# Finding each span's first edge with masks and small matmuls, and wider spans, in a graph network's opening

**Trace summary.** The page is one execution under the profiler, slowest core; times in us unless marked ns, Lnnn a source line. Parts: engine busy times, 40 slices in busy tenths (PEclk is TensorE's granted clock), DMA queues, the critical chain, the costliest instruction groups (busy, mean ns, idle before and its releaser), DMA issues. The chain is left out here.

```text
span 1331.6 us, 28651 instructions
## 1 busy us (share of the span) xinstructions
PE 1064.9 (80%) x8805; PEld 1005.5 (76%) x8806; DVE 719.2 (54%) x2052; ACT 553.3 (42%) x1413; POOL 349.1 (26%) x364
## 2 busy tenths in 40 slices
PE   0002469999989989998997999997199999999993
PEld 0002459899879979987996999887199999999993
DVE  0978854556456545645654565433255455455552
ACT  0504124443434424343442434421256566566562
POOL 2382400003101010210101021021144666456521
PEclk9997689999989989998998999996589999999997
DMA  7420020001001010100101010010565555645634
GB/s 214 158 69 16 0 94 3 25 1 40 13 30 31 10 42 1 40 14 29 32 10 42 1 40 12 21 25 20 183 166 156 128 130 134 164 91 144 145 48 120
DMA packets 67290, 87.93 MB, mean 66 GB/s; under 512 B 8992, under 2 KB 58450, under 8 KB 66839
## 3 DMA queue, kind: packets, MB, share of 16 engines
q1 hardware_dynamic: 41074, 54.88, 13.8%
q0 software_dynamic: 26112, 31.71, 11.1%
HBM read 63.87 MB, written 26.67 MB: 68 GB/s over the span
## 5 line engine op out<-in xcount | busy, mean ns | idle before, releaser
L835 PE MATMUL bank<-oh_k,oh_a 128*128 128x125 f16 x1250 | 190.6, 290 | 63.2 <-DVE oh_k L1191 44.1
L196 PE MATMUL bank<-hTh,w_ihh 128*128 128x250 f32 (+1 forms) x624 | 190.4, 305 | 4.8 <-DVE hTl L1427 4.7
L647 POOL DMA_INDIRECT rows_d<-rows,posu x50 | 65.3, 1306 | 486.4 <-DVE posu L1405 429.2
L713 ACT ACTIVATE counts<-bank 128x250 f16<-128x250 f32 (+3 forms) x325 | 121.9, 376 | 167.4 <-PE bank L835 164.6
L835 PEld LDWEIGHTS bank<-oh_k,oh_a 128*128 128x128 f16 x1250 | 115.9, 119 | 91.0 <-DVE oh_k L1191 41.6
L1191 DVE TENSOR_TENSOR oh_a<-iota_rep,a_tab 128x512 f16<-128x512 f16 (+1 forms) x325 | 142.5, 439 | 75.4 <-PE bank L835 57.8
L197 PE MATMUL bank<-hTl,w_ihh 128*128 128x250 f32 (+1 forms) x624 | 175.8, 282 | 0.0
L198 PE MATMUL bank<-hTh,w_ihl 128*128 128x250 f32 (+1 forms) x624 | 175.5, 281 | 0.0
L844 PE MATMUL bank<-counts,xn 128*128 128x250 f16 (+2 forms) x1300 | 172.8, 279 | 3.0 <-issue 2.8
L1901 DVE TENSOR_TENSOR gTl<-bank,gTh 128x256 fp32r<-128x256 f32 x224 | 94.8, 424 | 148.5 <-ACT gTh L1763 141.9
L844 PEld LDWEIGHTS bank<-counts,xn 128*128 128x128 f16 (+1 forms) x1300 | 130.9, 104 | 20.9 <-issue 4.1
(11 more groups left out here) (232 smaller groups left out, 2303.7 us busy)
## 6 DMA issues: line engine op xcount, KB each, us to landing
raw_e<-in_L_ffn_W SPq DMA_DIRECT2D x32, 512.0 KB, 7.0
x_blk<-rows_d SPq DMA_DIRECT2D x29, 260.0 KB
w1h<-in_L_ffn_W POOLq DMA_DIRECT2D x7, 1024.0 KB, 10.0
w2h<-in_L_ffn_W POOLq DMA_DIRECT2D x7, 1024.0 KB, 13.0
out<-acc_d SPq DMA_DIRECT2D x1, 3125.0 KB, 12.3
raw<-in_L_gnn_W_ih SPq DMA_DIRECT2D x6, 512.0 KB, 3.4
xn_row<-xn_d SPq DMA_DIRECT2D x12, 250.0 KB
x_row<-in_x SPq DMA_DIRECT2D x12, 250.0 KB
```

The costliest lines, as they stand in the source:

```text
L196: nc.tensor.matmul(out, lh, rh, start=start, stop=False)
L647: pool.indirect_dma_start(out=rows_d, out_offset=bass.IndirectOffsetOnAxis(ap=posu[:, u, c:c + 1], axis=0), in_=rows[:, u, :], in_offset=N ...
L713: a_.activation(to, of, ACT.Copy).then_inc(cnt_taken, 1)
L835: ins = t_.matmul(ps_cnt[r % 2][:, u * KEYS:(u + 1) * KEYS], a[:, :, u * HALVES + h], k[:, :, u * HALVES + h], start=(h == 0), stop=(h == ...
```

**Timings so far.**

| what | before |
| --- | --- |
| time, median of 3 | 1332.82 us |
| profiled execution: time / span | 1334.04 / 1331.6 us |
| TensorE matmul busy | 1064.9 us, 80% of the span |
| VectorE busy | 719.2 us, 54% |
| ScalarE busy | 553.3 us, 42% |
| GpSimd busy | 349.1 us, 26% |
| granted TensorE clock, mean | 0.937 of full speed |
| build matmuls L835, 125 columns | 1250, 190.6 us, mean 290 ns |
| aggregation matmuls L844, 250 columns | 1300, 172.8 us, mean 279 ns |
| one-hots L1191, 512 and 500 elements | 325 each, means 439 and 437 ns |
| copies of counts L713, 250 elements | 325, mean 376 ns |
| VectorE L1157, shift of 1280 integers | 1, 13.75 us |

**Reference program.**

```python
edge_index = jnp.stack([src, dst])                      # dst is sorted
xn = _layernorm(x, axis=-1)                             # x: 3125 x 256
agg = jax.ops.segment_sum(xn[src], dst, num_segments=N)
h = jax.nn.relu(agg @ W_rel + b_rel + xn @ W_root)      # 512 wide
gates = h @ W_ih.T + b_ih + b_hh
i, f, g, o = jnp.split(gates, 4, axis=-1)
c = jax.nn.sigmoid(i) * jnp.tanh(g)
gnn = (jax.nn.sigmoid(o) * jnp.tanh(c)) @ W_fc + b_fc
# mix: per head, k = ln(xn), v = ln(xn); kv = k.T @ v / N; xn @ kv + xn
x = x + gnn + mix(xn)
# ffn: top-2 of 8 experts, layer norm, gelu(x W1 + b1) W2 + b2, weighted
x = x + ffn(_layernorm(x))
```

**Change tried.** A window has 9 nodes and 375 edges in three parts of 125, in place of 5 nodes and 256 edges in two parts. A group of 250 nodes has 28 windows (the last is padded), worked on in 14 rounds of two, six matmuls a round, each 225 columns wide; before it had 25 rounds of four matmuls, 125 columns wide. The last stage has half as many rounds. Six rounds are built within the aggregation, eight between the gates; before ten and fifteen. TensorE's loops over rounds are written out.

The first edge is found in two steps. Every 275th value of dst (125 x 3 of them) is compared with all window starts, matmuls with ones count the results, and one gather brings 275 values per window, on which the count is finished. The edges are gathered from the inputs themselves and not from copies. There are three sets of tables (before five), each sent on by itself. The z scaling of the heads and the remainders of three weights move from GpSimd to VectorE; VectorE's steps stand in another order, with the one-hots of stage 0 ahead of the heads' statistics. The sums over the nodes come from a column of ones beside z. The loads of stage 0's rows are issued once the tables stand, and the wait for the mixing matrix moves from ahead of stage 0 to behind its aggregation.

```diff
-WIN = 5
-WINDOWS = NODES // WIN
-RUN = 256
-HALVES = RUN // P
-WPI = TPG
-ROUNDS = GROUP // (WIN * WPI)
-RING = 5
-EARLY = 2
-LATE = [[10, 11, 12], [13, 14, 15, 16], [17, 18, 19, 20], [21, 22, 23, 24]]
...
+WIN = 9
+PARTS = 3
+PART = 125
+RUN = PARTS * PART
+WPG = -(-GROUP // WIN)
+WPT = -(-TILE // WIN)
+WINDOWS = FULL_GROUPS * WPG + WPT
+SETS = -(-WINDOWS // P)
+WPI = 2
+SLICES = WPI * PARTS
+ROUNDS = WPG // WPI
+PADDED = WPG * WIN
+RING = 4
+EARLY = 6
+LATE = [[[6], [7], []], [[8], [9], []], [[10], [11], []], [[12], [13], []]]
...
+COARSE = 275
...
-            sp.dma_start(dst_raw[:, :], dst_v).then_inc(ld_dst, 16)
-            for to, of in zip(ends_d, (dst, src)):
-                sp.dma_start(to[0:EDGES].rearrange("(p c) -> p c", p=TILE),
-                             of.rearrange("(p c) -> p c", p=TILE)).then_inc(st_ends, 16)
+            sp.dma_start(few[:, :], dst.rearrange("(p c) -> p c", p=TILE)[
+                :, 0:COLS:COARSE], allow_slow_non_contiguous=True).then_inc(ld_few, 16)
...
-                if c == 0:
-                    sp.wait_ge(samp_ready, 1)
-                    sp.dma_start(samp_d.rearrange("(p c) -> p c", p=TILE), samp[:, :]).then_inc(
-                        st_samp, 16)
-                    sp.wait_ge(st_samp, 16)
-                    sp.dma_start(samp_b[0:TILE, :], samp_d.unsqueeze(0).broadcast_to(
-                        [TILE, SAMPLES])).then_inc(ld_sampb, 16)
...
+            pool.wait_ge(begin_ready, 1)
+            for k in range(SETS):
+                pool.indirect_dma_start(
+                    out=seg[:, k, :], out_offset=None,
+                    in_=dst.rearrange("(a b) -> a b", b=COARSE),
+                    in_offset=bass.IndirectOffsetOnAxis(ap=begin[:, k:k + 1], axis=1)
+                ).then_inc(ld_seg[k], 16)
+
+            def gather(k):
+                pool.wait_ge(start_ready, k + 1)
+                for to, of in ((e_dst, dst), (e_src, src)):
+                    pool.indirect_dma_start(
+                        out=to[:, k, :], out_offset=None,
+                        in_=of.rearrange("(a b) -> a b", b=RUN),
+                        in_offset=bass.IndirectOffsetOnAxis(ap=start[:, k:k + 1], axis=1)
+                    ).then_inc(ld_edges[k], 16)
...
-                g_.tensor_tensor(v, v, by_head(c, 2), ALU.mult).then_inc(z_ready, 1)
-            for c in range(1, 5):
-
-                pool.wait_ge(z_ready, c + 1)
-                if c > 1:
-                    pool.wait_ge(zsum_ready, c - 1)
-                g_.tensor_tensor(zsum, zsum if c > 1 else xs_chunk(0), xs_chunk(c),
...
+            for c in range(FEW):
+                pe.wait_ge(over_ready, c + 1)
+                for k in range(SETS):
+                    ins = t_.matmul(o[:, k:k + 1], over[:, c, k * P:(k + 1) * P],
+                                    ones16[0:TILE, :], start=False,
+                                    stop=c == FEW - 1 and k == SETS - 1)
+            ins.then_inc(pro_ready[b], 1)
...
+            def build(g, parity, it):
+
+                r = ring_at(parity, it)
                 n = ROUNDS * g + it
                 pe.wait_ge(oh_ready, n + 1)
-
-
-                pe.wait_ge(cnt_taken, n + (2 if r == 0 else 1))
-                T = tiles * HALVES
-                a = oh_a[:, r, 0:P * T].rearrange("p (a t) -> p a t", t=T)
-                k = oh_k[:, r, 0:KEYS * T].rearrange("p (k t) -> p k t", t=T)
-                for u in range(tiles):
-                    for h in range(HALVES):
-                        ins = t_.matmul(ps_cnt[r % 2][:, u * KEYS:(u + 1) * KEYS],
-                                        a[:, :, u * HALVES + h], k[:, :, u * HALVES + h],
-                                        start=(h == 0), stop=(h == HALVES - 1))
+                pe.wait_ge(cnt_taken, n + 1)
+                a = oh_a[:, r, :].rearrange("p (a t) -> p a t", t=SLICES)
+                k = oh_k[:, r, :].rearrange("p (k t) -> p k t", t=SLICES)
+                for u in range(WPI):
+                    for h in range(PARTS):
+                        ins = t_.matmul(ps_cnt[it % 2][:, u * KEYS:(u + 1) * KEYS],
+                                        a[:, :, u * PARTS + h], k[:, :, u * PARTS + h],
+                                        start=(h == 0), stop=(h == PARTS - 1))
                 ins.then_inc(cnt_ready, 1)
...
+            send_tables(0)
+            for it in range(ROUNDS):
+                build(0, 0, it)
+                if it in (5, 7):
+                    send_tables((it - 3) // 2)
...
+                early = rounds(s.build_tiles, range(EARLY))
+                for it in range(SRC_BLOCKS):
+                    if it % 3 == 2 and it // 3 < len(early):
+                        build(s.g + 1, 1 - s.parity, it // 3)
...
-                            for it in LATE[j][q:q + 1 + q // 2]:
-                                build(s.g + 1, it, it % RING, s.build_tiles)
+                        for it in rounds(s.build_tiles, LATE[j][q]):
+                            build(s.g + 1, 1 - s.parity, it)
...
+            for c in range(FEW):
+                v_.tensor_scalar(over[:, c, :], thr_row[:, :], few_f[:, c:c + 1], None,
+                                 ALU.is_gt).then_inc(over_ready, 1)
...
-            for k in range(SETS):
-                ins = v_.tensor_scalar(junk[:, 0:SAMPLES] if k % 2 else
-                                       junk[:, SAMPLES + 1:2 * SAMPLES + 1], samp_b[0:TILE, :],
-                                       thr[:, k:k + 1], 0.0, ALU.is_lt, ALU.add,
-                                       accum_out=cnt[:, k:k + 1])
...
+            def find(k):
+
+                dve.wait_ge(ld_seg[k], 16)
+                me.did(v_.tensor_scalar(junk, seg[:, k, :], thr[:, k:k + 1], 0.0, ALU.is_lt,
+                                        ALU.add, accum_out=fine[:, k:k + 1]))
+                me.settle()
+                me.did(v_.scalar_tensor_tensor(past[:, k:k + 1], fine[:, k:k + 1],
+                                               -float(COARSE), past[:, k:k + 1], ALU.add,
+                                               ALU.add))
+                me.settle()
+                v_.tensor_scalar(start[:, k:k + 1], past[:, k:k + 1], float(EDGES - RUN), None,
+                                 ALU.min).then_inc(start_ready, 1)
...
+                me.did(v_.tensor_scalar(e_blk, es, 7, None, ALU.logical_shift_right))
+                me.did(v_.tensor_scalar(edf, ed, thr[:, k:k + 1], float(SRC_BLOCKS),
+                                        ALU.subtract, ALU.mult))
+                me.settle()
+                v_.scalar_tensor_tensor(esf, e_blk, -float(P), es, ALU.mult, ALU.add)
+                me.did(v_.scalar_tensor_tensor(edf, edf, 2000.0, e_blk, ALU.min, ALU.add))
...
+            def one_hot(g, parity, it):
+
+                dve.wait_ge(cnt_ready, ROUNDS * g + (it + 1))
+                r = ring_at(parity, it)
+                at = bass.ds(SLICES * ROUNDS * g + it * SLICES, SLICES)
+                for to, tab, w in ((oh_a, a_tab, P), (oh_k, k_tab, KEYS)):
+                    ins = v_.tensor_tensor(
+                        to[:, r, :].rearrange("p (a t) -> p a t", t=SLICES),
+                        iota_rep[0:PART, 0:w, :],
+                        tab[:, at].unsqueeze(1).broadcast_to([PART, w, SLICES]), ALU.is_equal)
+                ins.then_inc(oh_ready, 1)
...
+            def weight_low(j, hi, lo):
+                if j == 0:
+                    dve.wait_ge(ld_whi, 48)
+                dve.wait_ge(ld_raw[j % 2], 16 * (j // 2 + 1))
+                v_.tensor_tensor(lo[:, :, :].rearrange("p k n -> p (k n)"), raw[:, j % 2, :],
+                                 hi[:, :, :].rearrange("p k n -> p (k n)"),
+                                 ALU.subtract).then_inc(wlo_ready, 1)
...
+            stats(0)
+            stats(1)
+            find(0)
+            bias(0)
+            find(1)
+            find(2)
+            stats(2)
+            bias(1)
+            stats(3)
+            bias(2)
+            keys(0)
+            low(0)
+            stats(4)
+            bias(3)
+            bias(4)
+            dve.wait_ge(const_ready, 1)
+            take_tables(0)
+            for it in range(ROUNDS):
+                one_hot(0, 0, it)
+                if it == 0:
+                    low(1)
+                if it == 2:
+                    low(2)
+                if it == 3:
+                    keys(1)
+                if it == 5:
+                    keys(2)
+                if it == 6:
+                    low(3)
+                if it == 9:
+                    low(4)
+            for j, (hi, lo) in enumerate((w_rel, w_root, w_fc)):
+                weight_low(j, hi, lo)
+            for k in range(SETS):
+                count_ok(k)
+            dve.sem_inc(ok_counted, 1)
+            dve.sem_inc(edges_used, 1)
...
+                z = squares[c % 2].rearrange("p (b f) -> p b f", f=ZROW)
+                by = head[:, 2, chunk_heads(c)].rearrange("p (b h) -> p b h", h=HEADS)
```

(150 more changed lines are left out.)

532 lines of the change are left out of this document (231 added, 301 removed).

**Outcome.** New time over old: 1.092, so slower.

The changed kernel takes 1456.05 us, the median of four runs (1453.35 to 1456.48), against 1332.86 us before, the median of four: the ratio is 1.092, with a 95% interval of 1.090 to 1.094. It is 9% slower. The profiled execution took 1453.35 us, its span is 1451.7 us.

The account below looks back on a forecast made before the run. The opening was taken as bound by a chain through VectorE, the twelve and a half stages behind by TensorE. Sum: 1332.8 - 75 (opening) - 20 (builds) - 5 (waits) = 1233 us, range 1208 to 1272.

Parts of the forecast that it names:

- The opening, 75 us earlier: Before stage 0: less mask, shift and scaling work lets the first stage start near 120 us, not 194.83: 75 us earlier.
- A build matmul of 225 columns still takes 0.11 us, so fewer of them save 20 us: In the stages: builds fall from 1150 to 966 matmuls, each still 0.11 us, saving 184 x 0.11 = 20 us.
- Some 5 us less of TensorE's waits: In the stages: fewer rounds may save some 5 us of TensorE's waits, though VectorE's one-hots hold 17% more elements.
- The strongest way to be slower: Builds' time goes with columns, 0.20 us each, +65 us; opening gains only 60 us; end at 1338 us; slower 0.03.

**Why the prediction was wrong.**

Forecast were 1233 us, faster; measured were 1456 us, slower. Four steps carried the forecast.

**The opening, 75 us earlier: right.** The first stage starts at 118.6 us where it started at 194.8, 76.2 us earlier; a start near 120 us had been forecast. The forecast got there with some 95 us of work for VectorE and 24 us of waits and loading. VectorE was busy for 96.4 of the 118.6 us. The search over 3125 samples is gone, and the one-hots no longer run beside GpSimd's scaling. Two small things were off. The 136 us read as VectorE's work of before hold some 4 us of stage 0: until 194.8 us it was 132.1 us. And four small scalings beside GpSimd's subtraction (12.19 us for five) took 1.03 to 1.11 us each, where one ahead of it took 0.18 us.

**A build matmul of 225 columns still takes 0.11 us, so fewer of them save 20 us: wrong, and the main cause of the outcome.** A build multiplies VectorE's one-hots into counts, six matmuls a round. One matmul takes 0.300 us. TensorE's busy time in stages 0 to 11 rose by 158 us, from 639 to 797 us, instead of falling by 20 us, and the builds account for all of it (161 rounds x 1.80 us is 290 us, where 287.5 rounds x 0.445 us were 128 us). The step was read from four 125-column builds and four 250-column aggregations that both took 0.44 to 0.45 us, as if the columns didn't matter. But the two differ in one more thing. The aggregation reads its counts side by side; the build reads one-hots that lie 8 bytes apart, because VectorE writes the four slices of a round interleaved. That the two took the same time was a coincidence: half the columns at twice the price. The change made both factors worse. There are fewer matmuls, but in all they move half as many columns again (966 x 225 for 1150 x 125), and with six slices these lie 12 bytes apart for 8. At the old distance the builds would take 161 x 1.21 = 195 us, 67 us more than before; the wider step adds 95 us. Reading the moving one-hots side by side, with nothing else changed (the counts are then wrong ones), took a round from 1.80 to 0.60 us and the kernel from 1456 to 1274 us, though it ran one more expert block; an 8-byte step gave 1.21 us and 1358 us. Reading only the stationary ones side by side left it at 1452 us, in one run, so the weight load has no part in it that could be measured.

**Some 5 us less of TensorE's waits: wrong in sign.** TensorE's waits for one-hots and copies of counts grew by 29 us, from 27.9 to 57.3 us. Where the loop over pairs of stages takes its next turn, VectorE stands twice for 5 to 6 us. The first build, now behind two source blocks instead of five, waits up to 11.2 us for its one-hot. With the six builds moved behind the fourteenth of the 25 source blocks and later, these waits fell to 21.7 us and the kernel to 1411 us. Such pauses were in the trace of before (4.35 and 3.68 us at one turn), and their four turns already cost 19.8 us; they cost 43.1 us after. The rest, 14.2 us, are short waits for the first one-hot of the other stages. All of TensorE's idle time in stages 0 to 11 grew by 27 us, from 43 to 70. Why VectorE stands there is not shown; no run took the loop away.

**The strongest way to be slower was named, but at well under half its size and with too small a chance.** It had a build's time grow with its columns at the price of before: 0.20 us, +65 us. That is what 225 columns cost at an 8-byte step: 0.202 us, with the builds read so and the kernel at 1358 us. The wider step adds another half, to 0.300 us. The sentence named the 12 bytes and then priced the columns alone, and the chance of slower was put at 0.03.

The sum: 1233 us forecast; opening -1 (76 for 75); TensorE's busy time in the stages +178 (158 more for 20 less); its idle time there +32 (27 more for 5 less); all behind stage 11 +11. That gives 1453 us, the time of the profiled execution; the median is 1456. The last term stood in no step of the forecast. It lies in stage 12: its gate matmuls take 33.0 us from the first to the last after the change, at a granted clock of 0.50, and took 20.9 us before, when the clock stood at full speed for the first 14 us of them. In the 20 us ahead of stage 12 TensorE was busy without a gap. Why the clock falls earlier there is left open; it is so in each of the new kernels.

The Trainium skill, "SBUF — State Buffer", section "Door 1: The DMA port swizzle", has SBUF in lines of 16 bytes, gives full bandwidth to consecutive accesses that hit the same line at least twice, and lets 16-bit data step by up to 8 elements for free. The traces agree that distance costs and don't agree with the free range: steps of 4 and 6 elements of 16 bits cost TensorE's moving side 2 and 3 times as much, though at a step of 4 each line is hit twice. The measurement decides.

A layout has a writer as well as a reader. One-hots laid out slice by slice, with the right counts, gave a round of 0.61 us on TensorE, but 1397 us in all. VectorE took 2.36 us instead of 1.24 us to make a round, and TensorE waited for it 126 us in the stages. The Trainium skill, "VectorE: DVE Perf Modes", section "What auto-detection actually checks", wants 16-bit data and a step of one in every tensor for the mode with two elements a cycle. The trace agrees: with the table's value repeated along the row, which is a step of zero, 1350 elements took 1.47 us from start to start, and 0.77 us with six values side by side.

**What to carry to other kernels.**

Count columns and not matmuls: fewer, wider ones can move more of them in all. Before a matmul is made wider, ask how far apart its moving elements lie, and get the price of a column from a row with that distance: equal times of two matmuls prove nothing if columns and distance differ together. Packing more slices into an interleaved tile makes each of TensorE's reads dearer; the layout that helps the engine that writes can charge the one that reads, and both sides belong in the sum. And an off-path engine's pause at the turn of a loop costs nothing only as long as the first consumer has enough other work ahead of it.

**What the hardware showed that was not expected.**

- The moving operand of a 16-bit matmul cost 0.44 ns a column side by side, 0.90 ns at 8 bytes and 1.33 ns at 12 bytes between elements, at the full granted clock (2.4 GHz): about one, two and three cycles. From 8 to 12 bytes the price went with the distance, 0.11 ns a byte.
- The stationary operand's step hardly showed: its load took 125 ns at 12 bytes and 117 ns side by side in the median (98 ns where both operands lay side by side), and a round stayed at 1.79 to 1.80 us.
- A small operation of VectorE was several times as long beside GpSimd's work: a scaling of 40 elements took 1.03 to 1.11 us beside its subtraction and 0.18 us ahead of it.
- The granted clock over stages 0 to 11 was 0.97 before the change, 0.95 after it, 0.98 with the later builds and 0.89 in the kernel where TensorE waited for VectorE most.
